# Two fused attentions with routed experts: small DVE operations go to POOL, products change places, list positions get two buffers

## The chip, the core and the metric

The kernel runs on one core of a Trainium2 chip. The metric is the device time of one execution in microseconds (us). TensorE is PE (its weight loads PEld), VectorE DVE, ScalarE ACT, GpSimd POOL, and SyncE, which only issues transfers, SP.

## What is computed

Sixteen batches of 128 rows by 256 columns go through four residual steps:

```python
x = x + xattn0(layernorm(x), ctx, ctx)      # 16 heads of 16
x = x + ffn0(layernorm(x))                  # 32 experts, 8 per row out of 4 of 8 groups, and a shared expert
x = x + xattn1(layernorm(x), ctx, ctx, mask)
x = x + ffn1(x)                             # layernorm with gamma and beta, 8 experts, 2 per row, residual
```

In ffn0 the scores are sigmoids of a router product plus a bias; a group counts by the sum of its two best scores, the best 4 groups stay, and of their experts the best 8. Each row's weights are normalised. ffn1 takes a softmax over 8 experts and its best 2.

## The kernel before

The program has five stages, one behind the other on every engine: attention 0 with the routing of ffn0, the routed experts of ffn0, attention 1 with the routing of ffn1, its experts, and the copy out. A tile is one batch of 128 rows. An attention is software-pipelined by hand: each engine has a `body(i, ...)`, called for i from -2 to 19, and in one call it does pieces of several tiles. Steps 4 to 11 are a hardware loop of four steps a turn, the others are written out. The flags `on[k]` say whether tile i+k exists. The engines meet through semaphores alone, so the order of the calls inside `body` is the order of the work on that engine's queue.

**PE** (from L954): in step i the scores of tile i (L974), the values product of the last head group of tile i-1 (`values(i-1, 3)`, L963), the router product and the ranks for tiles i-3 and i-4 (L1002 to L1008), in attention 0 the shared expert's gate and up product (L1014), in attention 1 half of `combine` (L947, eight products with the identity that sum the expert outputs of a later tile). Then the turning of the probabilities by head group (`turn_probs`, L981), the V product (L1028), the other half of `combine`, the turning of the attention output (L1036), the values of groups 0 and 1, the output product (L1049), the Q product (L1059), group 3's turning, the values of group 2, in attention 0 the shared expert's down product (L1070), the K product of tile i+2 (L1078), and last the turning of the normalised rows of tiles i+2 and i-2 (L1085, L1088). The V product writes bank VO, whose other part holds the router product and the ranks, so it waits for `ranked` (L1025), which DVE signals at L726 when it has read them.

**DVE** (from L762): the maxima of the four head groups (L758 and L760; in attention 1 each has a mask operation first), the reading of ranks and logits (`places_read`, L726), the division of the attention output (L778, L779), two normalisations (L657), in attention 0 the shared expert's gate (L791, L792), `places` (L736), the residual add (L800), `variance` (three instructions, L651 to L653, the last one adds epsilon), `route0` or `route1`, in attention 0 the add of the shared expert's output (L809), and the variance of tile i+3. A drain follows almost every operation (`link`, `done`). `places` first makes the slot numbers in attention 0 (`slots_of`, L728: a copy, five shifted adds of 128x32, and one add with a constant), then the list positions of the tile: `pos` (L745). It waits there (L744) until all scatters of the tiles before have landed.

**POOL** (from L436): `power` (L413, reciprocal root of the variance), `scatter` (L423: it copies `pos` to `gpos`, L420, drains, L421, and issues eight indirect transfers of a tile's rows to the experts' lists in attention 0, two in attention 1, L428), the add of the output bias to the residual (L454), in attention 1 gamma and beta (L446 to L449) and an add (L465).

**ACT** (from L518): it copies K (L526), the turned rows (L498), the exponentials of each head group (L506), the tanh (L539), the turned probabilities, V and Q out of the banks.

After the last tile's `pos`, `tables(l)` on PE and DVE (L1096, L822) counts the lists. `tails` (L255, issued by SP and ACT at L264) then writes a padding block behind each list. SP reads the lists for the experts (L346) once these blocks and all scatters have landed (L324 and L325).

Of the kernel before, what the change touches and what calls it, by code (L numbers as in the profile page):

```python
# [87 lines left out]
def build(nc, a, out):  # L88
    ctx = ExitStack()
    with ctx:  # L90
# [83 lines left out]
        vare = sb("vare", [P, 3])  # L174
        rstd = sb("rstd", [P, 3])
# [10 lines left out]
        pos = sb("pos", [P, TOP0], U32)  # L186
        gpos = sb("gpos", [P, TOP0], U32)
# [209 lines left out]
        def _(pool):  # L397
# [3 lines left out]
            pool.memset(vv[:, :, DK:VW], 1.0).then_inc(sem("consts"), 1)  # L401
            pool.memset(gsc[:], -BIG).then_inc(sem("consts"), 1)
# [20 lines left out]
            def scatter(l, t, rows, part):  # L423
                if part == 0:
                    pool.wait_ge(sem(f"pos{l}"), t + 1)
                    index(gpos[:, 0:TOPN[l]], pos[:, 0:TOPN[l]])
                for k in range(part * TOPN[l] // 2, (part + 1) * TOPN[l] // 2):
                    pool.indirect_dma_start(out=lists[l], out_offset=bass.IndirectOffsetOnAxis(ap=gpos[:, k:k + 1], axis=0),  # L428
                                            in_=rows[:, 0:ROWS[l]], in_offset=None).then_inc(sem(f"scat{l}"), 16)

            def attention(l):
                pool.wait_ge(sem("bo"), l + 1)
                if l == 1:
                    pool.wait_ge(sem("w1_in"), W1_IN)

                def body(i, half, quad, on):  # L436
                    rows = hrows[quad]
                    if on[2]:
                        power(l, 0, i + 2)
                    if l == 0:  # L440
                        if on[-4]:
                            scatter(0, i - 4, rows, 0)
                    elif on[-2]:
                        t, turned = i - 2, hrows[(quad - 2) % 4]
                        pool.wait_ge(sem("hn"), t + 1)
                        pool.tensor_copy(turned[:, D:D + 1], con[:, bass.ds(t + C_TOK, 1)])  # L446
                        pool.tensor_tensor(turned[:, 0:D], turned[:, 0:D], gamma[:], ALU.mult)
                        pool.drain()
                        pool.tensor_tensor(turned[:, 0:D], turned[:, 0:D], beta[:], ALU.add).then_inc(sem("hb1"), 1)  # L449
# [5 lines left out]
                    if l == 1 and on[-4]:  # L455
                        scatter(1, i - 4, rows, 0)
                        scatter(1, i - 4, rows, 1)
                    if on[-1]:
                        power(l, 1, i - 1)
                    if l == 0 and on[-4]:  # L460
                        scatter(0, i - 4, rows, 1)
                    if l == 1 and on[-1]:
                        pool.wait_ge(sem("h1"), i)
                        power(1, 2, i - 1)
                        pool.tensor_tensor(xr(i - 1), xr(i - 1), h1[:], ALU.add).then_inc(sem("xh"), 1)  # L465
# [30 lines left out]
        def _(act):  # L496
# [3 lines left out]
            def attention(l):  # L500
# [17 lines left out]
                def body(i, half, quad, on):  # L518
                    odd = quad % 2
                    q, k = qTs[l][1 - odd], kTs[l][1 - odd]  # L520
                    if on[1]:
# [7 lines left out]
                    if on[1] or on[-3]:  # L529
                        act.wait_ge(sem(f"eT_mm{l}"), i + 2)  # L530
                        if on[-4]:
                            act.wait_ge(sem(f"rt_mm{l}"), i - 3)
                        both(xhT, on[1], on[-3]).then_inc(sem(f"eT_c{l}"), 1)
                    if on[0]:
                        exps(i, 0)
                        exps(i, 1)
# [3 lines left out]
                    if on[0]:  # L540
                        probs_back(i, 0)
                        act.wait_ge(sem(f"v_mm{l}"), i + 1)
                        copy(vv[:, :, 0:DK], VO[:, 0:D].rearrange("p (h d) -> p h d", d=DK)).then_inc(sem(f"v_c{l}"), 1)
# [24 lines left out]
                    if on[0]:  # L568
                        probs_back(i, 2)
# [63 lines left out]
        def _(dve):  # L633
# [40 lines left out]
            def route0(t, rows):  # L674

                e1, s, sc, rep = (rsc[:, n, :] for n in range(4))
                picks_t = picks[0][:, bass.ds(t * E0, E0)]
# [10 lines left out]
                link(dve.max(top[:, 0, :], gsc[:, 0, :]))  # L688
                link(dve.memset(top[:, 0, TOPG:], -BIG))
                link(dve.match_replace(gsc[:, 1, :], top[:, 0, :], gsc[:, 0, :], BIG))  # L690
                link(dve.tensor_scalar(gsc[:, 1, 0:GRP], gsc[:, 1, 0:GRP], BIG, None, ALU.is_equal))
                link(mul(e1.rearrange("p (g n) -> p g n", n=GSZ), scg,
                         gsc[:, 1, 0:GRP].unsqueeze(2).to_broadcast([P, GRP, GSZ])))
# [34 lines left out]
            def slots_of(t, rows):  # L728

# [6 lines left out]
            def places(l, t, rows):  # L736
                en, topn = EN[l], TOPN[l]
                picks_t = picks[l][:, bass.ds(t * en, en)]
                if l == 0:
                    slots_of(t, rows)  # L740
# [522 lines left out]
```

## Time and profile before

| what | us |
|---|---|
| median of 3 runs (lowest to highest) | 1327.46 (1324.95 to 1331.28) |
| the profiled execution, its own time | 1326.12 |
| its span in the trace | 1324.3 |
| PE, DVE, ACT, POOL busy | 1074.3, 622.9, 468.1, 486.0 |
| granted TensorE clock, mean over the span | 0.917 |

The busy times are sums over stages of different kinds, so they say little of one stage. The span leaves out 1.8 us around the program. Drains, register operations and the issue of transfers are not in the busy time, so an engine that is 70% busy in a stretch can have no free moment there.

### The profile page before, as it was taken

Reading aid. Unit: us, or ns where it says so; the run is one execution under the profiler, and the core shown is the slowest. Engines: PE = TensorE matmul, PEld = TensorE weight load, DVE = VectorE, ACT = ScalarE, POOL = GpSimd, SP = SyncE. Lnnn points to the kernel's source line nnn. Section 1 sums busy time; section 2 is a strip of 40 time slices with the busy share of each in tenths; the row PEclk is TensorE's granted clock in tenths of the full one; section 3 lists DMA queues with packets and bytes.
Section 4 is the critical chain, followed back from the end, with each engine's and each line's share of the span. In section 5 each row is a group of like instructions: output and inputs, shape, how many; then the busy total and the mean of one; then the engine's idle time right before and its main releaser. Section 6 shows DMA issues by size and latency. Waiting matters only on the chain.

```text
span 1324.3 us, 25861 instructions
## 1 busy us (share of the span) xinstructions
PE 1074.3 (81%) x6792; PEld 913.1 (69%) x6793; DVE 622.9 (47%) x2325; ACT 468.1 (35%) x1251; POOL 486.0 (37%) x675
## 2 busy tenths in 40 slices
PE   4898788875259999999768888788775599999995
PEld 3777577763147777777657777677664599999995
DVE  2367667764425565665535556465664111111111
ACT  2665555540022222222226545445541122222221
POOL 2115555555515555555501233233324122222221
PEclk9999999996579999999989989889875699999998
DMA  6323443432554444444453323232211566666666
GB/s 231 105 79 135 139 139 125 142 110 82 178 165 157 156 151 156 155 152 158 149 191 116 100 97 129 77 127 87 82 37 38 158 181 181 181 185 182 184 179 187
DMA packets 98224, 184.17 MB, mean 139 GB/s; under 512 B 15696, under 2 KB 61648, under 8 KB 95696
## 3 DMA queue, kind: packets, MB, share of 16 engines
q1 hardware_dynamic: 75504, 131.30, 32.4%
q0 software_dynamic: 19776, 48.98, 11.7%
q10 hardware_dynamic: 2880, 3.17, 0.7%
q8 instruction: 24, 0.39, 0.1%
q14 instruction: 40, 0.33, 0.1%
HBM read 124.66 MB, written 60.83 MB: 140 GB/s over the span
## 4 chain that ended last, share of the span: by engine, by line
PE 33%; issue 33%; POOL 17%; DVE 5%; ACT 4%; DVEq 2%; DMA 2%; ACTq 1%; POOLq 1%; SPq 1%
PE ps L939 15%; POOL lists L428 8%; PE ps L933 5%; POOL acc L486 4%; PE ps L1147 4%; PE ps L947 3%; DVE negmax L760 3%; PE ps L963 3%; POOL slots L476 2%; PE ps L981 2%; ACT probs L506 2%; DVEq L636 2%; PE ps L974 2%; POOL rstd L416 1%; ACTq L264 1%
## 5 line engine op out<-in xcount | busy, mean ns | idle before, releaser
L428 POOL DMA_INDIRECT lists<-hrows,gpos x160 | 157.2, 983 | 73.5 <-issue 73.5
L963 PEld LDWEIGHTS ps<-vv,probsT 128*128 128x128 f32 x1024 | 132.5, 199 | 42.4 <-ACT probsT L498 30.1
L963 PE MATMUL ps<-vv,probsT 128*128 128x17 f32 x1024 | 135.0, 265 | 22.9 <-ACT probsT L498 22.9
L939 PE MATMUL ps<-arena 128*128 (+1 forms) x588 | 143.1, 387 | 12.7 <-DMA arena<-in_wsd 12.7
L476 POOL DMA_INDIRECT slots<-probsT,ids x144 | 140.1, 973 | 33.6 <-issue 33.2
L939 PEld LDWEIGHTS ps<-asT,arena 128*128 128x128 f32 x1184 | 145.8, 194 | 6.9 <-issue 1.9
L939 PE MATMUL ps<-asT,arena 128*128 128x128 f32 x1184 | 146.5, 278 | 2.6 <-DMA arena<-in_w 2.6
L1173 PE MATMUL ps<-arena,probsT 128*128 x576 | 136.2, 379 | 0.0
L939 PEld LDWEIGHTS ps<-arena 128*128 128x128 f32 x588 | 107.2, 192 | 24.8 <-issue 12.3
L981 PE MATMUL ps<-con,probs 128*128 128x128 f32 x512 | 85.2, 292 | 39.6 <-ACT probs L506 39.0
L416 POOL TENSOR_TENSOR rstd<-vare,con 128x1 f32<-128x1 f32 x80 | 44.6, 558 | 185.7 <-DVE vare L653 185.5
L1173 PEld LDWEIGHTS ps<-arena,probsT 128*128 128x128 f32 x576 | 103.9, 190 | 11.1
L981 PEld LDWEIGHTS ps<-con,probs 128*128 128x128 f32 x512 | 63.8, 150 | 60.5 <-ACT probs L506 46.5
L907 DVE TENSOR_SCALAR qT<-ps,now 128x256 f32<-128x256 f32 x36 | 17.4, 484 | 181.0 <-PE ps L1173 181.0
L615 ACT ACTIVATE probsT<-ps 128x512 f32<-128x512 f32 x74 | 44.2, 597 | 160.2 <-PE ps L1173 154.8
L933 PE MATMUL ps<-con,arena 128*128 128x128 f32 x372 | 62.0, 282 | 40.6 <-DMA arena<-lists 26.2
L498 ACT ACTIVATE arena<-ps 128x512 f32<-128x512 f32 x74 | 44.2, 597 | 126.7 <-PE ps L933 126.6
L506 ACT ACTIVATE probs<-probs,negmax 128x128 f32<-128x128 f32 x256 | 81.3, 390 | 21.1 <-DVE negmax L760 19.9
L933 PEld LDWEIGHTS ps<-con,arena 128*128 128x128 f32 x372 | 44.3, 143 | 59.5 <-issue 55.3
L485 POOL TENSOR_TENSOR scrap<-zeros 128x1 f32<-128x1 f32 x36 | 6.6, 183 | 213.6 <-DVE ids L908 213.6
L947 PE MATMUL ps<-arena,con 128*128 128x256 f32 x256 | 72.7, 437 | 13.1 <-DMA arena<-slots 10.3
L506 ACT ACTIVATE probs<-ps,negmax 128x128 f32<-128x128 f32 x256 | 71.7, 389 | 30.1 <-DVE negmax L760 30.1
(208 smaller groups left out, 1827.4 us busy)
## 6 DMA issues: line engine op xcount, KB each, us to landing
arena<-in_w SPq DMA_DIRECT2D x152, 256.0 KB, 2.9
arena<-lists SPq DMA_DIRECT2D x152, 160.0 KB, 2.5
arena<-slots SPq DMA_DIRECT2D x16, 1024.0 KB, 6.3
arena<-in_we SPq DMA_DIRECT2D x16, 768.0 KB, 5.1
arena<-in_w SPq DMA_DIRECT2D x16, 512.0 KB, 4.2
arena<-lists SPq DMA_DIRECT2D x39, 134.0 KB, 2.1
ctxk<-in_ctx SPq DMA_DIRECT2D x32, 128.0 KB, 2.2
ctxv<-in_ctx SPq DMA_DIRECT2D x32, 128.0 KB, 2.4
```

The costliest lines, as they stand in the source:

```text
L416: pool.tensor_tensor(rstd[:, k:k + 1], vare[:, k:k + 1], con[:, C_HALF:C_HALF + 1], ALU.pow).then_inc(sem(f"rstd{l}_{k}"), 1)
L428: pool.indirect_dma_start(out=lists[l], out_offset=bass.IndirectOffsetOnAxis(ap=gpos[:, k:k + 1], axis=0), in_=rows[:, 0:ROWS[l]], in_offs ...
L476: pool.indirect_dma_start(out=slots, out_offset=bass.IndirectOffsetOnAxis(ap=ids0[:, 2 * j + k:2 * j + k + 1], axis=0), in_=yo0[j][:, k * ...
L486: pool.indirect_dma_start(out=acc1, out_offset=bass.IndirectOffsetOnAxis(ap=ids1[:, 0:1], axis=0), in_=yo1, in_offset=None, compute_op=ALU ...
L506: x = act.activation(probs[:, hd, :], src, ACT.Exp, bias=negmax[:, hd:hd + 1])
L933: mm = pe.transpose(dst[:, c * P:(c + 1) * P], src[:, c * P:(c + 1) * P], ident)
L939: mm = pe.matmul(dst, lhs(c), rhs(c), start=c == 0, stop=c == KC - 1)
L947: mm = pe.matmul(QK[:, 0:D], ident, gat0[odd][:, k, :], start=k == 0, stop=k == TOP0 - 1)
L963: mm = pe.matmul(AV[:, hd * VW:(hd + 1) * VW], probsT[:, g % 2, n, :], vv[:, hd, :], start=True, stop=True)
L981: mm = pe.transpose(SC[g][:, n * P:(n + 1) * P], probs[:, g * HG + n, :], ident)
L1147: mm = pe.matmul(ps[6 + j][:, k * D:(k + 1) * D], act0T[j][:, k * P:(k + 1) * P], arena[:, bass.ds(at[k] + KC * 2 * I0, D)], start=True, s ...
L1173: mm = pe.matmul(ps[6][:, 0:D], act1T[:, f * P:(f + 1) * P], arena[:, bass.ds(at + W2AT + f * D, D)], start=f == 0, stop=f == FC - 1)
```

## The change

`slots_of` goes from DVE to POOL. There it starts when the tile's picks are there, ahead of `scatter`; each of its first six operations has a drain behind it. The add of epsilon goes from `variance` on DVE to `power` on POOL, with a drain. `power` for tile i+3 runs at the end of POOL's step i (for i+2 at the start of the step before), and the scatters are split around the two powers as 2, 4 and 2. `pos` and `gpos` have two buffers, and DVE waits for landed scatters at the end of its step. In attention 1 `places_read` comes between the maxima of groups 1 and 2. `places` moves ahead of the shared expert's gate, or of `combine`. `route0` is cut in two around the add of the shared output, and two of its operations become one. On PE `values(i-1, 3)` moves behind the router and shared products, `values(i, 2)` behind the shared down product, and the K product behind the turning of the rows. On ACT the copy of the turned rows moves ahead of K, the tanh between two groups of exponentials, and group 2's turned probabilities ahead of Q.

```diff
@@ power, slots_of, attention (POOL)
                 pool.wait_ge(sem(f"var{l}_{k}"), t + 1)
+                pool.tensor_tensor(vare[:, k:k + 1], stat2[:, k, 1:2], epsc[:], ALU.add)
+                pool.drain()
                 pool.tensor_tensor(rstd[:, k:k + 1], vare[:, k:k + 1], con[:, C_HALF:C_HALF + 1], ALU.pow).then_inc(sem(f"rstd{l}_{k}"), 1)
...
+            def slots_of(t, rows):
+                pool.tensor_copy(above[0][:, 0:E0], picks[0][:, bass.ds(t * E0, E0)])
+                pool.drain()
+                for n in range(5):
+                    pool.tensor_tensor(above[1 - n % 2][:, 0:E0], above[n % 2][:, 0:E0], above[n % 2][:, 1 << n:E0 + (1 << n)], ALU.add)
+                    pool.drain()
+                slot = rows[:, D:].rearrange("p (e n) -> p e n", n=2)[:, :, 1]
+                pool.tensor_tensor(slot, above[1][:, 0:E0], con[:, bass.ds(t + C_SLOT, 1)].to_broadcast([P, E0]), ALU.add)
...
+                    if l == 0:
+                        if on[-4]:
+                            pool.wait_ge(sem("picks0"), i - 3)
+                            pool.tensor_tensor(scrap[:, 3:4], zeros[:, 0:1], zeros[:, 0:1], ALU.add)
+                            slots_of(i - 4, rows)
+                            scatter(0, i - 4, rows, quad % 2, 0, 2)
+                        if on[-1]:
+                            power(0, 1, i - 1)
+                        if on[-4]:
+                            scatter(0, i - 4, rows, quad % 2, 2, 6)
+                        if on[3]:
+                            power(0, 0, i + 3)
+                        if on[-4]:
+                            scatter(0, i - 4, rows, quad % 2, 6, 8)
@@ variance, places, attention (DVE)
-                link(dve.bn_aggr(stat2[:, k, :], stat[:, k, 0:6]))
-                dve.tensor_scalar(vare[:, k:k + 1], stat2[:, k, 1:2], EPS, None, ALU.add).then_inc(sem(f"var{l}_{k}"), 1)
+                dve.bn_aggr(stat2[:, k, :], stat[:, k, 0:6]).then_inc(sem(f"var{l}_{k}"), 1)
...
-                wait(dve, f"scat{l}", t * (16 * topn))
-                done(dve.tensor_scalar(pos[:, 0:topn], top[:, 2, 0:topn], -1.0, None, ALU.add), f"pos{l}")
+                done(dve.tensor_scalar(pos[odd][:, 0:topn], top[:, 2, 0:topn], -1.0, None, ALU.add), f"pos{l}")
...
-                        for g in range(NG):
+                        for g in range(NG if l == 0 else 2):
                             maxima(i, g)
                     if on[-3] or on[-4]:
                         places_read(l, i - 3, on[-4], on[-3])
...
+                    if on[0] and l == 1:
+                        for g in range(2, NG):
+                            maxima(i, g)
...
+                    if on[-4]:
+                        if not on[-1]:
+                            dve.wait_ge(sem(f"scat{l}"), (i - 5) * (16 * TOPN[l]))
+                        places(l, i - 4, quad % 2)
...
+                    if on[-4] and on[-1]:
+                        wait(dve, f"scat{l}", (i - 4) * (16 * TOPN[l]))
...
-                    if on[-3]:
-                        (route0, route1)[l](i - 3, hrows[(quad - 3) % 4])
+                    if on[-3] and l == 0:
+                        route0(i - 3)
+                    if on[-3] and l == 1:
+                        route1(i - 3, hrows[(quad - 3) % 4])
...
                         add(xr(i - 4), xr(i - 4), VO[:, 0:D]).then_inc(sem("shared"), 1)
+                    if on[-3] and l == 0:
+                        route0_picks(i - 3, hrows[(quad - 3) % 4])
@@ attention (ACT)
+                    if on[1] or on[-3]:
+                        act.wait_ge(sem(f"eT_mm{l}"), i + 2)
+                        if on[-4]:
+                            act.wait_ge(sem(f"rt_mm{l}"), i - 3)
+                        both(xhT, on[1], on[-3]).then_inc(sem(f"eT_c{l}"), 1)
                     if on[1]:
...
                         exps(i, 3)
+                        probs_back(i, 2)
                     if on[1]:
@@ attention (PE)
                     if on[0]:
                         scores()
-                    if on[-1]:
-                        values(i - 1, 3)
...
                         combine(comb_half, 1 - odd, 0)
+                    if on[-1]:
+                        values(i - 1, 3)
                     if on[0]:
                         turn_probs(0)
...
                         turn_probs(3)
-                        values(i, 2)
...
+                    if on[0]:
+                        values(i, 2)
                     if on[2] or on[-2]:
...
+                    if on[2]:
+                        pe.wait_ge(sem(f"ctxk_in{l}"), (i + 3) * 16)
...
+                        mm.then_inc(sem(f"k_mm{l}"), 1)
```

The parts left out move blocks as told above, without other edits in them.

## Rows read from the trace of the kernel before

**Rows 1.** Stretches: length, busy us of PE, PEld, DVE, ACT, POOL, clock, DMA.
```profile
208.55:225.71 17.16, 14.99 (x112) 12.26 (x111) 12.78 (x50) 10.17 (x32) 9.79 (x12) 1.00 0.39 138
...
735.24:942.72 207.48, 167.88 (x1159) 145.49 (x1159) 122.62 (x395) 103.84 (x301) 65.09 (x106) 0.93 0.31 102
```
**Rows 2.** Timeline of DVE, attention 0: start, us, operation, idle before and its releaser.
```profile
216.37 0.41 DVE L657 TENSOR_SCALAR xn<-x_res,stat,rstd 128x256 f32 x1 [0.91 <-POOL rstd L416]
...
217.52 0.17 DVE L730 CAST above<-picks 128x32 f32 x1
217.77 1.26 DVE L644 TENSOR_TENSOR above<-above 128x32 f32<-128x32 f32 x5
219.21 0.24 DVE L734 TENSOR_SCALAR hrows<-above,con 128x32 f32<-128x32 f32 x1 [0.18 <-issue]
```
**Rows 3.** Timeline of POOL, attention 0, one tile from its list positions to the next.
```profile
202.94 0.20 POOL L420 TENSOR_TENSOR gpos<-pos,zeros 128x8 uint32<-128x8 uint32 x1 [4.33 <-DVE pos L745]
...
215.75 0.58 POOL L416 TENSOR_TENSOR rstd<-vare,con 128x1 f32<-128x1 f32 x1
220.47 0.20 POOL L420 TENSOR_TENSOR gpos<-pos,zeros 128x8 uint32<-128x8 uint32 x1 [4.14 <-DVE pos L745]
222.13 1.04 POOL L428 DMA_INDIRECT lists<-hrows,gpos  x1 [1.46 <-issue]
```
**Rows 4.** Line 421, POOL's drain, at 200 to 260 and 860 to 905: ns min/median/max.
```profile
L421 POOLq DRAIN  x4: 944/945/948, 202.9 to 255.8; - x4
...
L421 POOLq DRAIN  x2: 279/279/279, 874.6 to 895.3; - x2
```
**Rows 5.** Adds of 128x256 on POOL and on DVE: ns min/median/max.
```profile
L454 POOL TENSOR_TENSOR x_res<-x_res,brow x32: 721/726/747, 18.6 to 973.4; 128x256 f32<-128x256 f32 x16, 128x256 f32 x16
...
L644 DVE TENSOR_TENSOR x_res<-x_res,ps x22: 420/421/423, 100.0 to 289.1; 128x256 f32 x15, 128x256 f32<-128x256 f32 x7
```
**Rows 6.** Timeline: first list positions of attention 0, and its end up to the experts.
```profile
93.38 0.20 POOL L420 TENSOR_TENSOR gpos<-pos,zeros 128x8 uint32<-128x8 uint32 x1 [8.47 <-DVE pos L745]
...
349.20 0.17 DVE L745 TENSOR_SCALAR pos<-top 128x8 uint32<-128x8 f32 x1 [4.34 <-DMA lists<-hrows,gpos]
...
351.51 17.50 ACTq L264 DMA_DIRECT2D lists<-pad  x16
...
359.97 0.96 POOL L428 DMA_INDIRECT lists<-hrows,gpos  x1 [0.30 <-issue]
373.16 0.94 SPq L346 DMA_DIRECT2D arena<-lists  x2
```
**Rows 7.** Timeline of PE, attention 1, the step that starts at 882.29.
```profile
889.27 1.82 PE L939 MATMUL ps<-wat,ctxv 128*128 128x256 f32 x4 [2.08 <-DVE posm L644]
890.89 2.90 PE L947 MATMUL ps<-arena,con 128*128 128x256 f32 x8
...
896.07 0.66 PE L981 MATMUL ps<-con,probs 128*128 128x128 f32 x4 [0.83 <-ACT probs L506]
...
900.58 1.07 PE L963 MATMUL ps<-vv,probsT 128*128 128x17 f32 x8 [0.76 <-ACT probsT L498]
```
**Rows 8.** Two steps of attention 1, columns as in group 1: without ranks, without combine.
```profile
718.74:735.24 16.50, 14.83 (x111) 12.96 (x111) 9.83 (x24) 10.09 (x30) 4.66 (x9) 1.00 0.36 121
...
942.72:963.08 20.36, 15.79 (x101) 13.78 (x100) 11.41 (x38) 10.38 (x31) 6.76 (x12) 0.75 0.32 92
```
**Rows 9.** Timeline of DVE, attention 1, the same step: third maximum, ranks, attention output.
```profile
886.24 0.68 DVE L758 TENSOR_TENSOR probs<-ps,ceil 128x512 f32<-128x512 f32 x1
...
888.96 0.17 DVE L644 TENSOR_TENSOR posm<-ps,con 128x16 f32<-128x16 f32 x1
...
890.34 0.43 DVE L647 TENSOR_TENSOR attn<-ps,rden 128x256 f32<-128x256 f32 x1
```
**Rows 10.** First K product of attention 0 on PE; indirect transfers, us to landing.
```profile
15.21 2.07 PE L939 MATMUL ps<-ctxk,arena 128*128 128x128 f32 x8 [0.51 <-DVE brow L644]
...
lists<-hrows,gpos POOLq DMA_INDIRECT x160, 2.6
```

More of the change, by code:

```diff
@@ L185, in build @@
         posm = sb("posm", [P, 3, E0])
-        pos = sb("pos", [P, TOP0], U32)
-        gpos = sb("gpos", [P, TOP0], U32)
+        pos = [sb(f"pos{j}", [P, TOP0], U32) for j in range(2)]
+        gpos = [sb(f"gpos{j}", [P, TOP0], U32) for j in range(2)]
         flat = probs[:].rearrange("p h k -> p (h k)")
@@ L421, in index, with scatter @@
                 pool.drain()
-            def scatter(l, t, rows, part):
-                if part == 0:
+            def scatter(l, t, rows, odd, first, end):
+                if first == 0:
                     pool.wait_ge(sem(f"pos{l}"), t + 1)
-                    index(gpos[:, 0:TOPN[l]], pos[:, 0:TOPN[l]])
-                for k in range(part * TOPN[l] // 2, (part + 1) * TOPN[l] // 2):
-                    pool.indirect_dma_start(out=lists[l], out_offset=bass.IndirectOffsetOnAxis(ap=gpos[:, k:k + 1], axis=0),
+                    index(gpos[odd][:, 0:TOPN[l]], pos[odd][:, 0:TOPN[l]])
+                for k in range(first, end):
+                    pool.indirect_dma_start(out=lists[l], out_offset=bass.IndirectOffsetOnAxis(ap=gpos[odd][:, k:k + 1], axis=0),
                                             in_=rows[:, 0:ROWS[l]], in_offset=None).then_inc(sem(f"scat{l}"), 16)
+            def slots_of(t, rows):
[6 more added lines that the diff above has]
+                pool.tensor_tensor(slot, above[1][:, 0:E0], con[:, bass.ds(t + C_SLOT, 1)].to_broadcast([P, E0]), ALU.add)
             def attention(l):
@@ L434, in attention @@
                     pool.wait_ge(sem("w1_in"), W1_IN)
+                power(l, 0, 0)
                 def body(i, half, quad, on):
                     rows = hrows[quad]
[L438 to L449, printed above, removed]
                     if on[1]:
@@ L454, in body @@
                         pool.tensor_tensor(xr(t), xr(t), brow[:, l, :], ALU.add).then_inc(sem(f"biased{l}"), 1)
-                    if l == 1 and on[-4]:
-                        scatter(1, i - 4, rows, 0)
-                        scatter(1, i - 4, rows, 1)
-                    if on[-1]:
[L459 to L465, printed above, removed]
+                    if l == 0:
[12 more added lines that the diff above has]
+                            scatter(0, i - 4, rows, quad % 2, 6, 8)
+                    else:
+                        if on[-2]:
+                            t, turned = i - 2, hrows[(quad - 2) % 4]
+                            pool.wait_ge(sem("hn"), t + 1)
+                            pool.tensor_copy(turned[:, D:D + 1], con[:, bass.ds(t + C_TOK, 1)])
+                            pool.tensor_tensor(turned[:, 0:D], turned[:, 0:D], gamma[:], ALU.mult)
+                            pool.drain()
+                            pool.tensor_tensor(turned[:, 0:D], turned[:, 0:D], beta[:], ALU.add).then_inc(sem("hb1"), 1)
+                        if on[-4]:
+                            scatter(1, i - 4, rows, quad % 2, 0, 2)
+                        if on[-1]:
+                            power(1, 1, i - 1)
+                            pool.wait_ge(sem("h1"), i)
+                            power(1, 2, i - 1)
+                            pool.tensor_tensor(xr(i - 1), xr(i - 1), h1[:], ALU.add).then_inc(sem("xh"), 1)
+                        if on[3]:
+                            power(1, 0, i + 3)
@@ L672, in output_bias, with route0 @@
                 add(brow[:, l, :], brow[:, l, :], VO[:, 0:D]).then_inc(sem("bo"), 1)
-            def route0(t, rows):
-                e1, s, sc, rep = (rsc[:, n, :] for n in range(4))
-                picks_t = picks[0][:, bass.ds(t * E0, E0)]
+            def route0(t):
+                e1, s, sc = (rsc[:, n, :] for n in range(3))
                 dve.wait_ge(sem("rexp0"), t + 1)
@@ L726, in places_read, with places @@
                 done(add(posm[:, a:b, 0:en], RB[:, a:b, 0:en], plus[:, a:b, 0:en]), f"ranked{l}")
-            def slots_of(t, rows):
-                link(dve.tensor_copy(above[0][:, 0:E0], picks[0][:, bass.ds(t * E0, E0)]))
-                for n in range(5):
-                    link(add(above[1 - n % 2][:, 0:E0], above[n % 2][:, 0:E0], above[n % 2][:, 1 << n:E0 + (1 << n)]))
-                slot = rows[:, D:].rearrange("p (e n) -> p e n", n=2)[:, :, 1]
-                link(dve.tensor_scalar(slot, above[1][:, 0:E0], con[:, bass.ds(t + C_SLOT, 1)], None, ALU.add))
-            def places(l, t, rows):
+            def places(l, t, odd):
                 en, topn = EN[l], TOPN[l]
                 picks_t = picks[l][:, bass.ds(t * en, en)]
-                if l == 0:
-                    slots_of(t, rows)
                 add(picked[l][:], picked[l][:], picks_t)
@@ L1089, in body @@
                         last.then_inc(sem(f"eT_mm{l}"), 1)
+                    if on[2]:
+                        pe.wait_ge(sem(f"ctxk_in{l}"), (i + 3) * 16)
+                        if on[1]:
+                            pe.wait_ge(sem(f"q_c{l}"), i + 2)
+                        elif l == 1:
+                            pe.wait_ge(sem("comb"), i + 4)
+                        for m in range(KC):
+                            mm = product(QK[:, m * P:(m + 1) * P], lambda c: wk[:, c, m * P:(m + 1) * P], lambda c: ctxk[:, c, :])
+                        mm.then_inc(sem(f"k_mm{l}"), 1)
                 if l == 1:
```

34 lines of the change are left out of this document (12 added, 22 removed).

## The prediction

> **What bounds the kernel now.** I read the stretches first, step by step, because an attention and an expert stage have different limits; then the timeline of the engine that has no free time in a step; then what the others wait for.
>
> In attention 0 a full step takes 17.16 us, of which PE works 14.99 at full clock [rows 1]. DVE is busy for 12.78 alone, but the drains between its small operations fill the rest: the one longer wait for another engine is 0.91 us for POOL's `rstd` [rows 2]. So DVE sets this step. POOL works without a gap from the list positions at 202.94 to the end of the last `power` at 216.33, 13.4 us, and then idles 4.14 us until the next positions [rows 3]: POOL is second, not far behind.
>
> The end of attention 0 is a chain of its own. The last `pos` comes at 349.20 after 4.34 us of waiting for landed scatters; it starts 17.50 us of padding blocks; the lists are read at 373.16, though POOL issued its last scatter by 360.93 [rows 6].
>
> In attention 1 the ten steps from 735.24 to 942.72 take 20.75 us each, at a mean granted clock of 0.93 [rows 1]. A step that differs mainly in having no ranks takes 16.50 at 1.00 [rows 8]. The difference shows in PE's timeline: the V product waits 2.08 us for `posm`, and that product and the half of `combine` behind it then run slowly (1.82 and 2.90) [rows 7]. The clock's mean is a mixture of its two levels, 2.4 GHz for the most part and 1.2 GHz after the wait; the missing 0.07 of 20.75 is another 1.45 us. Of the 4.25 us between the two steps, wait and clock make 3.5, and 0.7 is left for the router and rank products themselves.
>
> **Attention 1, ten full steps.** The maxima of groups 2 and 3 go behind the reading of the ranks. They last from 886.24 to 888.96, 2.72 us, so `posm` ends at 886.41 instead of 889.13 [rows 9]. PE was ready at 889.27 - 2.08 = 887.19 [rows 7], so the wait goes, with 0.8 us to spare. What is late next is the attention output: DVE ends it at 890.77, 8.48 after the step's start at 882.29 [rows 9], and its order up to there keeps its length. PE, 3.5 us earlier, comes to turn it at about 890.5, so I count 0.3 us of wait. The 0.83 us for the exponentials of group 2 stay; the 0.76 us for group 2's turned probabilities [rows 7] go, since ACT makes these before Q and PE takes them later. A step is then 16.50 + 0.7 - 0.76 + 0.3 = 16.75. The K copy on ACT now ends about when `combine` wants its bank, for which I add 0.25: 17.0. Ten steps save 3.7 each, **37 us**. The bounds are 2.1 (the wait alone goes, the clock stays low) and 4.2 (the step without ranks is reached).
>
> Steps 13 to 15 have no `combine`; the one shown takes 20.36 at clock 0.75 [rows 8]. PE comes to the attention output even earlier there, and that doesn't move, so I take 1 us each, between nothing and 3.7: **3 us**. Steps 0 to 2 lose the 0.76 us: **2 us**. Behind the last tile `pos` no longer waits for the scatter just before it; attention 0 shows 4.34 us for such a wait of eight transfers [rows 6], here there are two, so between nothing and 4.3 I take **2 us**. The K product behind the turning costs at the start, where nothing hides it: between nothing and one product of 2.07 us [rows 10], I take **1 us lost**. Together 43 us.
>
> **Attention 0.** DVE gives away `slots_of`, from 217.52 to 219.45, 1.9 us, the wait of 0.91, and three small operations of some 0.25 us with their drains: it needs about 13.6 us. PE needs its 15 and a wait or two. POOL becomes the bound, and its sum decides. It keeps its 13.4 us [rows 3]. A drain takes 0.28 us, counted with the 0.20 us operation under it, when no transfer was issued since the drain before, and 0.94 behind a tile's eight transfers [rows 4]. I take the difference, 0.08 a transfer, to be paid once however many drains share it; it stands in the 13.4 already. An add of 128x32 lies between 0.20 (128x8) [rows 3] and 0.73 (128x256) [rows 5], by length 0.25, so with drain and restart 0.39. Six such pairs are 2.3, the dummy operation and the last add 0.5, and two epsilon adds with drains 0.7: 3.5 us, and POOL's tile becomes 16.9.
>
> The Trainium skill, page "GPSIMD Engine Reference", section "Performance versus the Vector engine", gives a two-input add on GpSimd 1.96 times its time on VectorE, and so speaks against the move. The rows here give 726 to 421 ns at 256 columns, 1.7 times [rows 5].
>
> Now tile 0's `gpos` stands at 93.38 and tile 15's `pos` at 349.20 [rows 6], 255.8 us for 15 tiles. After the change nine tiles take 16.9, three (no `power` for a coming tile) 15.7, three in the tail 14.9, in all 244, with 2 for the loop's first turn 246: **10 us less**. Tile 0 also starts earlier, since `places` no longer stands behind the gate and the slots (3 us), and four steps lose 0.76 each: **6 us**. POOL then issues its last scatter by 345. The last `pos` waits for tile 13's scatters alone, which land around 317; 24 us later (349.20 to 373.16) the padding is down, at 341. The lists can be read when tile 15's scatter has landed, at 348, and both streams together may cost some more: 352 instead of 373. That is 21 us, less 1 for the start: **20 us**. Between POOL's small operations at nothing (27 us saved) and every drain at 0.94 (below) this is the widest term.
>
> **Edits at nothing.** ACT's reorderings: ACT is busy 10.38 of 20.36 us [rows 8]; if the copy of the turned rows came late, router and shared products behind it on PE would. `power` of tile i+3 now stands behind six scatters on POOL and is wanted only in DVE's next step; if POOL lags by more than that, DVE's normalisation waits for it, and that is how POOL's 16.9 will hold DVE back. POOL's new wait for `picks0` holds back its scatters and both powers; the picks are there before POOL is. DVE's wait for scatters at the end of a step, with the next maxima behind it, is for the tile before, whose transfers were issued a step ago (2.6 us to landing [rows 10]). SP's queue passes nothing new: it has K's and V's loads to issue after products that come at about the same place.
>
> **Sum.** 43 + 20 = 63. The profiled execution took 1326.12, 1.3 below the median; 1326.1 - 63 = **1263 us**.
>
> **The rivals.**
>
> *The clock stays low in attention 1.* PE now waits before the attention output. If it waits there for more than my 0.3 us and runs slowly behind it, as the step without `combine` does at 0.75 [rows 8], the step is 18.5, and 15 us of the 37 and the 3 are lost: 1281. For it: 0.3 is a difference of two near numbers. Against: waits of 0.83 and 0.76 us stand in a step at 1.00 [rows 8]. Chance 0.15.
>
> *POOL's operations are twice DVE's.* DVE's five adds take 1.26 us, 0.25 each with their drains [rows 2]; twice that is 0.5 where I count 0.39 for a pair, 0.9 us for eight pairs, some 13 us over the stage: 1276. Against it: an operation of 128x8 takes 0.20 on POOL [rows 3]. The page's 1.96 would act in this way. Chance 0.08.
>
> *A drain waits for the landing of transfers issued just before.* No row shows it, since every drain at line 421 comes when all have landed. It would be 2.6 - 1.0 = 1.6 us [rows 10], three times in a tile of attention 0, less the 0.7 counted: 4.2 us on nine tiles, 2.6 on four, 0.9 on three, 51 us at POOL's end; the lists would be read at about 399, 26 late. In attention 1 the second `power` stands behind two transfers, some 10 us in all. 1326 + 26 - 33 = 1319. Chance 0.08.
>
> *Slower: every drain costs what most of them show.* If 0.94 us is the price of a drain on POOL at that place and not of the transfers before it, a pair costs 1.03 instead of 0.39. Eight pairs are 5.2 us more a tile, POOL's end moves by 76 us and the lists are read 51 late, while attention 1 still saves about 34: 1343. It decides from about 0.87 us a pair. For it: it is the usual duration in attention 0. Against: the drain of the same line takes 0.28 in attention 1, behind another drain [rows 4]. Chance 0.07.
>
> **How the numbers follow.** The forecast has 0.58; 0.04 is left for mixtures. Its own terms leave 1246 (27 and 50 saved, and a little more) at the low end; the high end takes in the first two rivals and both at once, 1294, and goes to 1300. That holds 0.81 of the chance and leaves out the last two. About 0.5%, 6.6 us, is what a measurement of this kernel can tell from no change. Faster by more: 0.58 + 0.15 + 0.08, half of the landing case and half of the mixtures, 0.87. Within: 0.05. Slower: 0.08.
>
> **What would show it.** In attention 1, V products with no idle time for `posm`, steps near 17 us and a clock near 1.00. In attention 0, POOL without idle time at 16.9 a tile, DVE waiting for `rstd`, the add with its drain at 0.39. At the end of attention 0, padding beside scatters and lists read near 352. I am wrong if the drains on POOL are long (step above 18 in attention 0), if PE's wait only moves to the attention output and the clock stays, or if the lists are read later than 365.

## The result and the profile after

The changed kernel takes 1310.12 us (median of 4 runs, 1304.06 to 1311.65) against 1329.21 (1324.95 to 1331.28): ratio 0.985 [0.981, 0.988], 19 us faster where 63 were forecast. The profiled execution took 1309.35, span 1307.5.

I cut both spans at two events, the first read of the lists by the experts of stage 0 and the first score products (Q times K) of attention 1:

| | before | after | difference | forecast |
|---|---|---|---|---|
| start to lists read | 373.16 | 405.88 | **+32.7** | -20 |
| lists read to first score products | 314.8 | 315.7 | +0.9 | +1 |
| these to the end | 636.3 | 585.9 | **-50.4** | -44 |

So attention 1 came out as forecast and somewhat better, and attention 0 went the other way. Stretches of after, columns as in [rows 1]: two steps of attention 0, then the ten steps of attention 1 that answer to [rows 1], then the one that answers to [rows 8].
```profile
160.83:184.46 23.63, 16.87 (x111) 14.53 (x111) 10.82 (x42) 10.29 (x31) 12.11 (x22) 0.86 0.30 102
...
209.59:229.97 20.38, 16.04 (x112) 13.79 (x111) 10.88 (x44) 10.38 (x31) 12.14 (x23) 0.92 0.34 116
766.09:934.07 167.98, 155.19 (x1160) 139.03 (x1159) 115.07 (x361) 104.19 (x300) 71.42 (x136) 0.98 0.38 126
...
934.07:952.25 18.18, 15.83 (x101) 13.91 (x100) 12.22 (x39) 10.49 (x30) 7.51 (x15) 0.72 0.35 103
```
The ten steps fall from 207.48 to 167.98, 16.80 each. Steps 4 to 13 of attention 0 lie between 15.4 and 25.1, where 17.16 was the usual one before; in the two shown no engine is busy for more than 17 us. The first of the two is step 8, where the hardware loop takes its second turn. It is long in every version (22.06 before, 22.68 with the semaphores of the fourth experiment), so its length alone shows nothing; but steps around it are long too, three of them 24.7 to 25.1. What fills them stands in POOL's timeline, one tile from `gpos` to `gpos` (answers to [rows 3]):
```profile
160.36 0.20 POOL L424 TENSOR_TENSOR gpos<-pos,zeros 128x8 uint32<-128x8 uint32 x1
161.35 1.00 POOL L432 DMA_INDIRECT lists<-hrows,gpos  x1 [0.79 <-issue]
162.66 0.97 POOL L432 DMA_INDIRECT lists<-hrows,gpos  x1 [0.30 <-issue]
163.65 0.20 POOL L418 TENSOR_TENSOR vare<-stat,epsc 128x1 f32<-128x1 f32 x1
169.23 0.57 POOL L420 TENSOR_TENSOR rstd<-vare,con 128x1 f32<-128x1 f32 x1 [5.38 <-issue]
...
173.87 0.96 POOL L432 DMA_INDIRECT lists<-hrows,gpos  x1 [0.30 <-issue]
174.84 0.21 POOL L418 TENSOR_TENSOR vare<-stat,epsc 128x1 f32<-128x1 f32 x1
176.66 0.57 POOL L420 TENSOR_TENSOR rstd<-vare,con 128x1 f32<-128x1 f32 x1 [1.60 <-issue]
...
180.55 0.25 POOL L437 CAST above<-picks 128x32 f32 x1
181.46 0.24 POOL L440 TENSOR_TENSOR above<-above 128x32 f32<-128x32 f32 x1 [0.66 <-issue]
181.85 1.41 POOL L440 TENSOR_TENSOR above<-above 128x32 f32<-128x32 f32 x4 [0.15 <-issue]
...
183.69 0.21 POOL L424 TENSOR_TENSOR gpos<-pos,zeros 128x8 uint32<-128x8 uint32 x1
```
The idle time "issue" hides a drain: nothing that the profile shows holds POOL, and between the epsilon addition and the power there stands only the new drain. It takes 5.38 us behind two scatters and 1.60 behind four. The slots' operations follow each other in 0.39 us, as forecast; only their first drain shows 0.66 here (1.5 to 4.2 in the last tiles, where six or eight scatters stand just before it). The tile, from one `gpos` to the next, takes 23.3 us, of which 16.9 were foreseen.

The trace also records when each transfer lands. For the drains behind two scatters (in us; the load is SP's 768 KB of expert weights, one a step):
```
second scatter issued  load issued  last landing  drain ends  wait before the power
162.66                 162.20       169.02        169.14      5.38
186.01                 185.84       192.08        192.21      5.10
250.18                 250.99       255.18        255.31      4.03
143.05                 145.47       145.54        145.67      1.52
209.32                 210.95       212.64        212.76      2.35
327.35                 none         329.85        329.97      1.53
```
Each drain ends 0.12 or 0.13 us after the last landing, however late that is, and 0.20 or 0.21 after it behind four scatters (0.29 behind six, 0.37 behind eight). The wait ahead of a power is long (3.6 to 5.4) where the load is issued within a microsecond of the scatters.

The end of attention 0, timeline of after (answers to [rows 6]):
```profile
95.17 0.20 POOL L424 TENSOR_TENSOR gpos<-pos,zeros 128x8 uint32<-128x8 uint32 x1 [0.73 <-DVE pos L761]
...
384.14 8.47 SPq L265 DMA_DIRECT2D lists<-pad  x7
...
390.04 1.78 POOL L440 TENSOR_TENSOR above<-above 128x32 f32<-128x32 f32 x5 [4.15 <-issue]
...
392.16 0.20 POOL L424 TENSOR_TENSOR gpos<-pos,zeros 128x8 uint32<-128x8 uint32 x1
402.06 0.96 POOL L432 DMA_INDIRECT lists<-hrows,gpos  x1 [0.31 <-issue]
405.88 2.50 SPq L347 DMA_DIRECT2D arena<-lists  x4
```
From the first `gpos` to the last there are now 297.0 us (246 forecast, 256.1 before). The end came as forecast: the padding no longer follows the last positions, and the lists are read 13.7 us behind the last `gpos` instead of 23.7. The start isn't earlier: step 0 takes 18.90 us, at clock 0.58, instead of 14.41.

Attention 1, the step of after that starts at 900.97, PE and then DVE (answers to [rows 7, 9]):
```profile
906.14 1.03 PE L967 MATMUL ps<-wat,ctxv 128*128 128x256 f32 x4
907.00 1.89 PE L975 MATMUL ps<-arena,con 128*128 128x256 f32 x8
...
909.64 0.44 PE L961 MATMUL ps<-con,attn 128*128 128x128 f32 x2 [0.31 <-DVE attn L670]
...
911.71 0.66 PE L1009 MATMUL ps<-con,probs 128*128 128x128 f32 x4 [0.83 <-ACT probs L529]
```
```profile
901.08 0.41 DVE L679 TENSOR_SCALAR h<-x_res,stat,rstd 128x256 f32 x1 [1.10 <-POOL rstd L420]
...
905.55 0.17 DVE L667 TENSOR_TENSOR posm<-ps,con 128x16 f32<-128x16 f32 x1
```
The V product has no idle time ahead of it and takes 1.03 instead of 1.82, `combine`'s half 1.89 instead of 2.90. PE waits 0.31 us for the attention output and 0.83 for the exponentials, and the 0.76 for the turned probabilities is gone: these three are the forecast's numbers. DVE's 1.10 us for `rstd` is new; the `power` it waits for stands behind a drain that ends at 900.38, 0.12 us after the last landing of two scatters.

### The profile page after: what moved, and what is told of

Read it like the earlier page. It is cut to its first block, busy times and chain, and to the rows that moved or that the text cites. A ratio compares the mean times of both kernels' runs of the same rounds, so it can differ in the third digit from the quotient of the medians.

```text
span 1307.5 us, 25868 instructions
## 1 busy us (share of the span) xinstructions
PE 1075.1 (82%) x6792; PEld 929.6 (71%) x6793; DVE 585.6 (45%) x2117; ACT 471.3 (36%) x1251; POOL 532.1 (41%) x884
## 4 chain that ended last, share of the span: by engine, by line
issue 40%; PE 22%; POOL 20%; POOLq 7%; DVE 4%; DVEq 3%; DMA 1%; ACT 1%; SPq 1%; ACTq 0%
PE ps L967 10%; POOL lists L432 8%; PE ps L961 4%; POOL acc L509 4%; PE ps L1176 4%; DVEq L659 3%; POOLq L419 2%; POOL slots L499 2%; POOL rstd L420 2%; POOLq L438 2%; DVE negmax L776 2%; POOLq L441 2%; PE ps L975 2%; PE ps L991 1%; POOL x_res L457 1%
## 5 line engine op out<-in xcount | busy, mean ns | idle before, releaser
L991 PEld LDWEIGHTS ps<-vv,probsT 128*128 128x128 f32 x1024 | 144.5, 210 | 12.1 <-issue 7.9
L1009 PE MATMUL ps<-con,probs 128*128 128x128 f32 x512 | 90.2, 304 | 39.9 <-ACT probs L529 39.3
L1009 PEld LDWEIGHTS ps<-con,probs 128*128 128x128 f32 x512 | 67.0, 158 | 49.2 <-ACT probs L529 42.5
L638 ACT ACTIVATE probsT<-ps 128x512 f32<-128x512 f32 x74 | 44.2, 597 | 160.3 <-PE ps L1202 154.6
L529 ACT ACTIVATE probs<-ps,negmax 128x128 f32<-128x128 f32 x256 | 73.3, 388 | 23.3 <-DVE negmax L776 23.3
L521 ACT ACTIVATE probsT<-ps 128x512 f32<-128x512 f32 x128 | 77.6, 606 | 6.0 <-PE ps L1009 6.0
L418 POOL TENSOR_TENSOR vare<-stat,epsc 128x1 f32<-128x1 f32 x80 | 15.5, 193 | 155.6 <-DVE stat L675 154.9
```

What stands on the lines that cost most here:

```text
L521: return act.activation(dst, src, ACT.Copy)
L529: x = act.activation(probs[:, hd, :], src, ACT.Exp, bias=negmax[:, hd:hd + 1])
L638: act.activation(act1T[:, k * 512:(k + 1) * 512], ps[2 + k][:], ACT.Silu).then_inc(sem(f"silu1_{k}"), 1)
L991: mm = pe.matmul(AV[:, hd * VW:(hd + 1) * VW], probsT[:, g % 2, n, :], vv[:, hd, :], start=True, stop=True)
L1009: mm = pe.transpose(SC[g][:, n * P:(n + 1) * P], probs[:, g * HG + n, :], ident)
```

## The experiments

In the first four, theory A is that a drain on POOL waits for the landing of the transfers issued before it, and theory B that POOL's moved operations are dear in themselves. The base is the changed kernel, 1310 us; "lists read" is the time at which SP first reads the experts' lists. The code is shortened.

**The epsilon addition back on DVE** (POOL keeps the slots and their drains):
```
+ DVE:  tensor_scalar(vare[k], stat2[k, 1:2], EPS, None, ALU.add)
- POOL: tensor_tensor(vare[k], stat2[k, 1:2], epsc, ALU.add); drain()
```


> The changed kernel with the epsilon add back on DVE: no add and no drain in POOL's power; the slots stay on POOL. Theory A (a drain on POOL waits until the scatters issued just before it have landed): the two longest waits of a tile, 2.3 us and 1.6 us behind two and four scatters, and the stragglers go; POOL's tile falls from 20 to 25 us to about 17, the lists are read near 355 instead of 406, about 1260 us. Theory B (POOL's added operations cost the time by themselves): two adds with their drains are 0.7 us a tile, some 11 us over 16 tiles, about 1298 us.

Measured: 1258.2 us, ratio to before 0.946 [0.941, 0.951], lists read at 354.8. POOL's tile takes 16.2 us: six slot pairs cost what the forecast gave them.

**The slots back on DVE** (the epsilon and its two drains stay on POOL):
```
- POOL: slots_of(i - 4, rows)
+ DVE:  slots_of(t, rows), at the head of places
```


> The changed kernel with the slot numbers back on DVE, at the head of places; the epsilon add stays on POOL. Theory A: the waits in power stay, only 2.8 us of operations and one short wait of 0.7 us leave POOL's tile; it stays near 18 to 21 us, lists read near 385, about 1288 us. Theory B: the bulk of the added operations is gone, 2.8 us a tile over 16 tiles, and attention 0 is as fast as before or faster; lists read near 360, about 1262 us.

Measured: 1287.6 us, 0.970 [0.963, 0.976], lists read at 372.2. Two drains alone cost more than six slot pairs with theirs (29 us between the two versions).

**Both back on DVE** (the two edits above together).

> The changed kernel with both pieces back on DVE: what is left is the order of the products, the places and the two buffers. Both theories: POOL's tile is again about 13.4 us of work, DVE bounds attention 0 at 16 to 17 us a step, lists read near 350, about 1255 us. If it stays above 1295, neither POOL piece but the new order is what costs attention 0 its time.

Measured: 1249.3 us, 0.940 [0.934, 0.946], lists read at 340.5. Both theories said nearly this (1255, lists near 350); it shows that the rest of the change, the new order and the two buffers, by itself saves 32.7 us up to the lists.

**All work stays on POOL, the new drains become semaphores** that the operation raises and POOL itself waits for:
```
- pool.tensor_tensor(vare ...); pool.drain()
+ pool.tensor_tensor(vare ...).then_inc(eps); pool.wait_ge(eps, t + 1)
- pool.tensor_tensor(above ...); pool.drain()
+ pool.tensor_tensor(above ...).then_inc(shifted); pool.wait_ge(shifted, t * 6 + n + 2)
```


> The changed kernel with all its POOL operations, but each new drain (in power and behind the slots' copy and adds) replaced by a semaphore that the operation raises and POOL waits for. Theory A: nothing waits for landing any more, POOL's tile is the 16.9 us that were forecast, lists read near 352, about 1255 us. Theory B: the operations are the same, so the time is that of the changed kernel, 1300 to 1312 us.

Measured: 1237.63 us (1237.19 to 1245.92), 0.932 [0.926, 0.938], lists read at 341.25. POOL's timeline, columns as above, and two stretches, one of each attention:
```profile
207.89 0.97 POOL L432 DMA_INDIRECT lists<-hrows,gpos  x1 [0.30 <-issue]
208.89 0.22 POOL L418 TENSOR_TENSOR vare<-stat,epsc 128x1 f32<-128x1 f32 x1
209.18 0.60 POOL L420 TENSOR_TENSOR rstd<-vare,con 128x1 f32<-128x1 f32 x1
209.97 1.04 POOL L432 DMA_INDIRECT lists<-hrows,gpos  x1 [0.19 <-issue]
...
219.40 1.54 POOL L440 TENSOR_TENSOR above<-above 128x32 f32<-128x32 f32 x5
```
```profile
209.11:224.40 15.29, 14.37 (x112) 12.30 (x111) 10.85 (x43) 10.30 (x31) 11.24 (x21) 1.00 0.45 146
715.48:859.75 144.27, 135.85 (x1045) 122.00 (x1044) 105.94 (x333) 94.42 (x270) 66.86 (x126) 1.00 0.40 133
```
The power follows the addition after 0.08 us instead of 1.5 to 5.4, a slot pair takes 0.31, the tile 16.3, and the steps 15.3 and 16.03 at full clock. It is the fastest version here, 17 us under theory A's figure. The first, second and fourth decide against theory B: the same operations on the same engine cost 72 us less once nothing waits for landings.

Set beside the version with both pieces on DVE, it shows one thing more. The lists are read at nearly the same time (341.25 and 340.51): with the work on POOL the way from the second step's score products to the last ones is 8.6 us shorter, and from there to the lists it is 9.2 us longer; POOL's last five tiles take 13.8 to 14.8 each where they take 12.1 to 14.4 in the other. So even without drains the two moves gain nothing up to the lists; what the version with semaphores is ahead stands behind them (894.2 us to the end against 903.5).

**The weight load kept away from the scatters.** First SP was made to wait, ahead of the load, for the second power of the step (the changed kernel otherwise):
```
+ sp.wait_ge(rstd0_0, i + 4)
  sp.dma_start(arena[...], we0[...])
```


> The changed kernel (1310 us) with its drains, and one wait added on SP: the 768 KB load of expert weights in a step of attention 0 is issued only when the second power of the step is done, so that it runs beside neither of the drains behind scatters. Theory A1 (drains wait for landings, and landings take 4 to 5 us instead of 2 when the weight load is issued beside them): the waits ahead of pow are 2.3 us and 1.6 us in every step, steps of attention 0 near 20, lists read near 385, 1285 to 1292 us. Theory A2 (the long waits have another cause, and the load only happens to stand beside them): waits of 4 to 5 us stay in about half of the steps, lists read near 405, 1303 to 1315 us.

Measured: 1341.7 us, 1.009 [1.005, 1.012], with steps of 22 to 25 from the fifth on. Neither theory said that, and two rows tell why. In POOL's timeline the slots' first drain, which now stands beside the load, takes the long wait; in PE's the V product waits, since K's and V's loads queue behind the weight load, and its wait, on SP (issued at 216.16 and 216.74).
```profile
222.19 0.24 POOL L441 TENSOR_TENSOR above<-above 128x32 f32<-128x32 f32 x1 [3.27 <-issue]
```
```profile
221.62 2.07 PE L968 MATMUL ps<-arena,ctxv 128*128 128x256 f32 x4 [6.13 <-DMA ctxv<-in_ctx]
```
The long wait moved with the load, but my wait on SP was a cost of its own, so the total decides nothing. Hence a cleaner one: all sixteen loads in the last full step.
```
+ if i == NT - 1: for m in range(NT): sp.dma_start(arena[piece m], we0[piece m])
```


> The changed kernel (1310 us) with its drains; all sixteen 768 KB loads of expert weights are issued in the last full step of attention 0 instead of one in each step, so that no load runs beside the scatters of the steps before. Only attention 0 up to its last full step is to be read; what comes behind it pays for the late load. Theory A1 (drains wait for landings; the load beside them makes the long ones): the waits ahead of pow are about 2.3 us behind two scatters and 1.6 us behind four, none above 3; full steps of attention 0 near 20 instead of 15.4 to 25.1, that is 12 to 20 us less up to the last scores. Theory A2 (long waits have another cause): steps of 23 to 25 us stay. Theory A3 (the drain's wait is a fixed price of its own, not a landing): drains end at other times than 0.1 to 0.2 us after the last landing.

Measured: 1306.3 us, 0.980 [0.974, 0.985]; up to the last score products of attention 0 it saves 18.2 us (304.08 to 285.89), 1.9 of them in step 0. POOL's timeline of one tile:
```profile
190.39 0.20 POOL L426 TENSOR_TENSOR gpos<-pos,zeros 128x8 uint32<-128x8 uint32 x1
...
193.69 0.20 POOL L420 TENSOR_TENSOR vare<-stat,epsc 128x1 f32<-128x1 f32 x1
195.41 0.57 POOL L422 TENSOR_TENSOR rstd<-vare,con 128x1 f32<-128x1 f32 x1 [1.52 <-issue]
...
202.82 0.57 POOL L422 TENSOR_TENSOR rstd<-vare,con 128x1 f32<-128x1 f32 x1 [1.60 <-issue]
...
209.99 0.20 POOL L426 TENSOR_TENSOR gpos<-pos,zeros 128x8 uint32<-128x8 uint32 x1
```
Without a weight load beside them the waits ahead of the power are 1.0 to 2.8 us behind two scatters and 1.6 behind four, and the tiles 19.6 to 20.8. The only waits above 3 stand beside the sixteen loads, 5.20 ahead of a power (a tile of 24.6) and 4.62 and 5.19 ahead of the slots. The drains still end 0.12 or 0.13 us after the last landing, and 0.21 behind four scatters: theory A1. One step of PE is still 24.14, but the next is 15.16, and POOL's tiles beside them are 19.6. So of the 6.4 us that the tile shown above lies over 16.9, 2.7 are ordinary landings (19.6) and the rest is the load beside them.

**One buffer of positions again**, on the version with semaphores, with the old wait of `pos` for all scatters of the tile before:
```
- pos[odd], gpos[odd]
+ pos[0], gpos[0], and ahead of pos: wait(dve, scat, t * 16 * topn)
```


> The kernel with semaphores (1237.6 us), with one buffer of pos and gpos again and the old wait of pos for all scatters of the tile before. Theory E (POOL's own work sets attention 0, and pos for the next tile is back just in time because power, bias and slots lie between the last scatter and the next gpos): 0.3 to 0.8 us a tile and 2 to 4 us at the end, lists read at 347 to 357 instead of 341, attention 1 up to 3 us longer: 1244 to 1256 us. Theory F (the two buffers are what removed POOL's idle time of 4.1 us a tile): steps near 18.5 to 20, lists read at 380 to 395, 1276 to 1292 us.

Measured: 1254.4 us, 0.946 [0.939, 0.953], lists read at 353.9, 3.1 of the 12.6 lost in step 0. DVE waits 1.9 to 3.1 us for landings at `pos` in a usual step, but POOL's tile stays at 16.2: the slots give `pos` time to come. Of the rest 7.0 us are lost behind the last `gpos` (waits of 6.39 and 6.87 at the last two `pos`, and the padding follows the last one) and 2.5 ahead of it, where in one step PE, behind the delayed DVE, waits 4.29 us for `sact`. Theory E, at the upper end of its range; the 4.14 us that POOL idled before [rows 3] don't come back.

**Attention 1: the maxima whole again**, on the version with semaphores:
```
- for g in range(NG if l == 0 else 2): maxima(i, g)   (and the later loop)
+ for g in range(NG): maxima(i, g)
```


> The kernel with semaphores in place of the new drains (1237.6 us), with one edit taken back: in attention 1 all four maxima stand ahead of the reading of the ranks again. Theory C (the saving of attention 1 comes from the early reading of the ranks, which lets PE go on without waiting for posm): steps of attention 1 go from 16.0 us back to between 18 and 20.7, ten full steps and three more, so +27 to +50: 1265 to 1288 us, and the wait for posm of about 2 us and a granted clock below 1.00 are there again. Theory D (PE's and ACT's new order is enough, because other work now stands ahead of the product that waited): steps stay within 0.5 us of 16.0, 1235 to 1245 us.

Measured: 1272.5 us, 0.957 [0.952, 0.962]; from the lists read to the end 921.8 us instead of 894.2, so 27.6 us stand behind the lists. The other 8 stand ahead of them, where the edit changes nothing, 4.9 of them in step 0. And **the reverse: this edit alone in the kernel before.**

> The kernel before (1327 to 1331 us) with one edit of the change: in attention 1 the maxima of groups 2 and 3 stand behind the reading of the ranks. Theory C1 (the early reading alone is enough): steps of attention 1 near 17, 1285 to 1295 us. Theory C2 (it takes both the early reading and PE's new order): the wait for posm goes, but PE then waits elsewhere and its clock stays below 1.00; steps 18.5 to 20, 1305 to 1325 us.

Measured: 1304.9 us, 0.980 [0.975, 0.985]; from the lists read to the end 923.4 instead of 951.1, 27.8 us. The V product on PE, first with the maxima whole, then with them split in the kernel before:
```profile
847.48 1.10 PE L964 MATMUL ps<-wat,ctxv 128*128 128x256 f32 x4 [2.10 <-DVE posm L667]
```
```profile
877.72 1.03 PE L942 MATMUL ps<-wat,ctxv 128*128 128x256 f32 x4
```
The wait for `posm` comes back with one edit and goes with the other, and the usual steps of the second are 17.03 at clock 1.00, with three of 20.1 to 21.6 among the ten. Theory C holds for the first. Of the second, seven steps are those of C1 and the total is just under C2's range, 4.6 us of it lost in a step 0 of 19.03. The early reading alone takes the wait away, as C1 has it; but two of the long steps run at clocks of 0.75 and 0.77 without a wait that explains it, and in the third PE waits 2.54 us for exponentials, so the ten steps average 18.2 at 0.94. Why these three are long stays open. The split is worth 28 us behind the lists whichever way it is tried; the rest of the 57 us between 951.1 and 894.2 belongs to the change's other edits, and how they share it in attention 1 is not shown.

**Only the epsilon left on POOL**, with its semaphore; the slots on DVE.

> The kernel with semaphores (1237.6 us), with the slots' additions back on DVE, so that only the epsilon addition is left of what POOL took over. Theory G (POOL still sets the tiles of attention 0 once nothing waits for landings: 16.3 us from one gpos to the next, beside 15.1 to 15.4 that PE takes): POOL's tile falls by about 2.7 to 13.6, the cover is gone and DVE, with 1.9 us back, sets the step at 15.4 to 16; the tail's three short tiles save 1 to 2 us each; lists read at 328 to 340, 1222 to 1237 us. Theory H (DVE needs the relief as much as POOL does): steps at 16.2 to 16.7 as with both moves taken back, lists read at 338 to 345, 1237 to 1250 us.

Measured: 1246.1 us, 0.936 [0.930, 0.941]. The total is in theory H's range, but it doesn't decide. Of the 12 us between the profiles of this version and of the one with semaphores, 4.8 stand in step 0 and 6.2 in one step of attention 1 (22.40 instead of 16.17), and the edit acts in neither. The rest bears out a half of each theory. The usual steps are 15.5 to 16.3 and POOL waits for DVE's positions, 2.31 us in the row below: DVE sets them, which is 6.6 us up to the last score products. From there to the lists it is 5.6 us shorter, as theory G had it of the short tiles.
```profile
213.59 0.20 POOL L424 TENSOR_TENSOR gpos<-pos,zeros 128x8 uint32<-128x8 uint32 x1 [2.31 <-DVE pos L758]
```

## Why the prediction was wrong

**The step that failed** is in the part on attention 0: "I take the difference, 0.08 a transfer, to be paid once however many drains share it". Every drain of [rows 4] came when its transfers had landed, so the rows could give only that price. Behind transfers still under way a drain on POOL waits for the last of them to land: mostly 1.5 to 2.4 us ahead of a power, 3.6 to 5.4 with the weight load issued within a microsecond. So a tile that was to take 16.9 us takes 19.5 to 23.8 in the full steps, and the lists are read at 405.88 instead of 352. Semaphores in place of the new drains take all of it away. The rival that described this mechanism had a chance of 0.08 and put POOL's end 51 us later; measured, the way from the first `gpos` to the last is 297.0, 51 over the forecast's 246. That its size is so exact is partly chance: it counted 1.6 us three times a tile, where the slots' first drain shows 0.7 in most full tiles, with other work between the scatters and it, and it knew nothing of the load.

**POOL's operations** were right. A slot pair was put at 0.39 and takes 0.39; with the epsilon on DVE the tile is 16.2. The Trainium skill, page "GPSIMD Engine Reference", section "Performance versus the Vector engine", has 1.96 times VectorE's time for an add of two inputs of 2048 columns. At the 32 columns here the ratio is smaller: the add takes 0.24 to 0.25 us on POOL and took 0.19 on DVE, 1.3 times. The rival of operations twice as dear as DVE's is out: it had 0.5 for a pair.

**Where the forecast's attention 0 holds:** with semaphores the lists are read at 341 instead of the 352 forecast, the usual step is 15.1 to 15.4, and POOL's tile is 16.3 where 16.9 was said. That POOL is the bound was right too, at the end of the stage above all; but the gain was put down to the relief of DVE, and with both pieces left on DVE it is the same (340.5). It belongs to the other edits. The 10 us at the end (padding beside the last tiles) came even with the drains. The earlier start (6 us forecast) didn't show in the profiled execution of after, where 4.5 us went into a slow step 0; with semaphores the first `gpos` stands at 86.85 instead of 93.38.

**Attention 1** was right in its mechanism and nearly in size. The ten steps saved 39.5 us (37 forecast, 16.80 a step against 17.0), steps 0 to 2 saved 2.8 (2), steps 13 and 14 2.2 (1 each), and behind the last score products 5.9 went. The waits of 0.31 and 0.83 are the ones that were counted, and the clock is 0.98 over the ten steps, so the rival with the low clock is out there; behind them, in the step of 18.18, the clock is still 0.72. What was missed is that the drain stands in attention 1 too: with the semaphore DVE no longer waits for `rstd`, and the step is 16.03.

**The two buffers** were credited with freeing POOL. In the version with semaphores they are worth 13.5 us, leaving out the 3 in step 0, which lies ahead of any scatter: 7.0 behind the last `gpos`, 2.5 ahead of it and 4 behind the lists, but nothing in POOL's usual tile.

**The rivals' price.** The slower rival, every drain at 0.94, fell: 20 drains between the slots' operations took 314 to 356 ns.
```profile
L441 POOLq DRAIN  x20: 314/326/356, 181.4 to 247.2; - x20
```

## What to carry to other kernels

On POOL, which also issues transfers, a drain was no short fence here: before work with a drain is moved to such an engine, look at what it has issued just before, and price the drain at the landing, not at the duration that it shows elsewhere. Where only the engine's own result is needed, a semaphore that the operation raises and the engine waits for stood in for it here, at 0.08 us. Ask, too, what the engine that takes work over does at the end of the stage: POOL gave back in its last tiles what DVE gained in the steps. And a price whose rows all come from one situation (here: everything landed) has to be bounded for the other one, with a chance that says how little the rows know.

## What was not expected of the hardware

The length of such a wait depends on work on another queue: with a 768 KB load issued beside two scatters of one tile they landed 6.1 us after the second one's issue (186.01 to 192.08) instead of 2.5 (143.05 to 145.54). In that case 15 of the 16 landing records of the last scatter were there by 190.81, and the drain waited for the sixteenth.

Step 0, which has nearly the same work in all versions, takes 13.9 to 19.0 us: 14.09 in the version with semaphores and 18.99 in the one with the maxima whole, whose attention 0 is the same code. In the long ones PE's products take nearly twice as long: the Q product of step 0 takes 2.05 us in after, at a granted clock of 0.58, and took 1.14 before. The clock of the stretch doesn't always tell it: with only the epsilon on POOL that product takes 2.06 in a step of 18.87 whose clock reads 1.00. Some 5 us between single profiles therefore belong to no edit; why PE is slower there stays open.
